# A graph layer's lone dense tiles: their statistics moved into the step ahead

**Profiler page.** One profiled execution on the slowest core, in us unless ns is written; L12 is line 12 of the kernel. 1 busy time (PEld: TensorE's weight loads), 2 busy tenths in 40 slices (PEclk: granted clock), 3 DMA queues, 4 the chain that ended last, 5 costly groups with the idle time before them and its releaser, 6 DMA issues.

```text
span 1930.9 us, 32188 instructions
## 1 busy us (share of the span) xinstructions
PE 1682.9 (87%) x8504; PEld 1343.3 (70%) x8504; DVE 1549.2 (80%) x5686; ACT 1145.1 (59%) x2662; POOL 1152.0 (60%) x1214
## 2 busy tenths in 40 slices
PE   7987889989989888988899888899988888888886
PEld 4666777777777777776677777777767666766675
DVE  8788999989999999999888888888755555655554
ACT  5656888888888888888566565565622222222221
POOL 4005777777777677774344444444257777777775
PEclk9998999999999999999999999999999999999998
DMA  5236999999999999999799999999766666666664
GB/s 158 77 104 213 331 339 338 331 325 337 352 331 337 333 337 336 335 341 325 263 334 327 321 328 319 331 331 328 264 208 194 204 196 194 198 201 194 195 197 126
DMA packets 212889, 522.87 MB, mean 271 GB/s; under 512 B 40520, under 2 KB 41953, under 8 KB 212582
## 3 DMA queue, kind: packets, MB, share of 16 engines
q1 hardware_dynamic: 144309, 367.78, 55.3%
q0 software_dynamic: 53856, 127.06, 22.5%
q10 hardware_dynamic: 14544, 25.97, 4.2%
HBM read 290.08 MB, written 233.96 MB: 271 GB/s over the span
## 4 chain that ended last, share of the span: by engine, by line
PE 24%; POOL 16%; issue 7%; DMA 2%; DVE 1%; ACT 0%; SPq 0%; POOLq 0%; DVEq 0%; ACTq 0%
PE bank L1185 11%; POOL out L580 8%; POOL msg L533 8%; PE pair L1201 6%; PE bank L1174 3%; DMA msg<-states,idx_slots 2%; PE bank L1181 1%; PE bank L1227 1%; PE bank L1230 1%; PE bank L1215 0%; DMA xin<-in_x 0%; PE bank L1220 0%; PE bank L1218 0%; DVE rows L798 0%; DMA rows<-states 0%
## 5 line engine op out<-in xcount | busy, mean ns | idle before, releaser
L1185 PE MATMUL bank<-W,hT 128*128 128x256 f32 x3136 | 745.6, 381 | 0.0
L1185 PEld LDWEIGHTS bank<-W,hT 128*128 128x128 f32 x3136 | 599.3, 191 | 87.0 <-issue 0.3
L533 POOL DMA_INDIRECT msg<-states,idx_slots x396 | 382.1, 965 | 366.5 <-PE pair L1201 208.5
L533 POOL DMA_INDIRECT xe<-in_x,idx_ends_sb x396 | 376.3, 950 | 121.4 <-issue 114.9
L998 ACT ACTIVATE msg<-pair 1x258 f32<-1x258 f32 x591 | 218.7, 370 | 385.3 <-DMA msg<-states,idx_slots 191.4
L1201 PE MATMUL pair<-msg,S 128*128 128x258 f32 x1188 | 371.0, 394 | 52.2 <-issue 44.8
L533 POOL DMA_INDIRECT vv<-node_table,idx_tab x198 | 187.8, 949 | 208.3 <-DMA node_table<-tab 123.5
L1201 PEld LDWEIGHTS pair<-msg,S 128*128 128x128 f32 x1188 | 205.6, 192 | 120.9 <-issue 97.2
L636 DVE TENSOR_TENSOR osb<-bank,xin 128x512 f32<-128x512 f32 x392 | 269.4, 687 | 23.1 <-PE bank L1185 21.3
L648 DVE BATCH_NORM_STATS2 st<-xin 128x6 f32<-128x256 f32 x784 | 274.1, 412 | 7.6 <-DMA xin<-in_x 7.5
L1174 PE MATMUL bank<-ident,xn 128*128 128x128 f32 x1568 | 210.4, 277 | 74.5 <-ACT xn L1014 74.5
(11 more groups left out here) (157 smaller groups left out, 1881.6 us busy)
## 6 DMA issues: line engine op xcount, KB each, us to landing
xin<-in_x SPq DMA_DIRECT2D x196, 512.0 KB
out<-osb SPq DMA_DIRECT2D x196, 512.0 KB
states<-vout SPq DMA_DIRECT2D x198, 258.0 KB, 4.9
rows<-states SPq DMA_DIRECT2D x198, 258.0 KB
states<-msg SPq DMA_DIRECT2D x99, 258.0 KB, 7.7
own_x<-xe ACTq DMA_DIRECT2D x99, 256.0 KB
xe<-own_x SPq DMA_DIRECT2D x99, 256.0 KB, 3.4
xe<-in_x,idx_ends_sb POOLq DMA_INDIRECT x396
```

Of the source, the lines that this page charges most:

```text
L533: pool.indirect_dma_start(out=to, out_offset=None, in_=table, in_offset=bass.IndirectOffsetOnAxis(ap=index, axis=0), bounds_check=bound, o ...
L1185: last = t.matmul(mm[k][:, j * D:(j + 1) * D], hT[:, d % 2, k, o:o + P], W123[:, c, :], start=False, stop=j == 1 and c == DC - 1)
```

**Starting point.**

- median of 3 runs: 1929.29 us (1928.2 to 1933.02)
- profiled execution, time: 1932.64 us
- profiled execution, span: 1930.9 us
- busy: PE, DVE, ACT, POOL: 87%, 80%, 59%, 60%
- first pass, 220 to 480 us: DVE, PE, ACT busy: 241.96, 233.12, 223.81 us of 260
- DMA there: mean busy share 1.00, 334 GB/s

**Task.**

```python
h = relu(layernorm(x))
for W, b in ((W1, b1), (W2, b2), (W3, b3)):      # on the edges and a loop at each node
    g = h @ W
    h = segment_sum(g[src] * norm[:, None], dst) + b   # norm = dinv[src] * dinv[dst]
x = x + h
h = relu(layernorm(x))
out = x + h @ Wsparse        # Wsparse[src, dst] = edge_weight, inside 256 x 256 only
```

**Change tried.** The lone step after every fifth edge step (`shared`) has no statistics and no chain of its own. Its tile (`beside`, d + 1) is loaded in the step ahead as the queue's order goes, has its four statistics taken there after the two other sets, and goes through that step's chain, which is 12 wide in place of 8 (the columns behind it shift by 4: 18 in all in place of 14). ScalarE normalises the tile in the lone step, from the columns of the chain ahead. To make room, some buffers used only early share memory with others.

```diff
-            return 14 if edge_pass(es[2]) == 1 else 12 if edge_pass(es[0]) == 1 else 4 if is_dense(d) else 0
+            return 18 if edge_pass(es[2]) == 1 else 16 if edge_pass(es[0]) == 1 else 4 if is_dense(d) else 0
+
+        def beside(e, d):
+
+            return d + 1 if edge_pass(e) == 1 and e % EVERY == EVERY - 1 else None
+
+        def shared(es, d):
+            return es == NO_EDGES and LEAD <= d < LEAD + STEPS + STEPS // EVERY and (d - LEAD) % (EVERY + 1) == EVERY
...
-                chain += width(now, d) > 0
+                chain += width(now, d) > 0 and not shared(now, d)
...
-                if is_dense(d):
+                if is_dense(d) and not shared(es, d):
                     load(d)
                 if edge_pass(es[4]) in (1, 2):
                     store_edges(es[4], edge_pass(es[4]))
                 if is_dense(back(d, 4)):
                     store(d - 4)
+                if beside(es[0], d):
+                    load(beside(es[0], d))
...
-                dense, added = is_dense(d), is_dense(back(d, 2))
-                n = 8 if k == 1 else 4 if dense else 0
+                dense, added = is_dense(d) and not shared(es, d), is_dense(back(d, 2))
+                other = beside(e, d)
+                n = 12 if other else 8 if k == 1 else 4 if dense else 0
+                if shared(es, d):
+                    hi = 0
...
                     for j in range(4):
                         last = v.bn_stats(st[:, 4 + j, :], xe[:, e % SLOTS, j, :])
+                if other:
+                    dve.wait_ge(x_ld[other % SLOTS], 16 * (other // SLOTS + 1))
+                    for j in range(4):
+                        last = v.bn_stats(st[:, 8 + j, :], xin[:, other % SLOTS, j, :])
...
-            def normalise(d, q, r):
+            def normalise(d, q, r, first=0):
 
 
                 act.wait_ge(tp_ready, 2 * d + 2)
-                chains[0] += 1
+                chains[0] += first == 0
                 act.wait_ge(nb_ready, chains[0])
                 for j in range(4):
-                    last = a.activation(xn[:, d % 2, j, :], xin[:, d % SLOTS, j, :], ACT.Relu, scale=rs(r)[:, j:j + 1],
-                                        bias=nb[:, q, j:j + 1])
+                    last = a.activation(xn[:, d % 2, j, :], xin[:, d % SLOTS, j, :], ACT.Relu, scale=rs(r)[:, first + j:first + j + 1],
+                                        bias=nb[:, q, first + j:first + j + 1])
...
-                if is_dense(d) and k != 1:
+                if shared(es, d):
+                    normalise(d, 1 - q, before[0], 8)
+                elif is_dense(d) and k != 1:
                     normalise(d, q, r)
+                before[0] = r
```

More of the change, by code:

```diff
@@ L83, in gnn @@
         iota = sb("iota", [P, HALF + 2], F16)
-        below = sb("below", [P, HT])
         W = [sb(f"W{k}", [P, DC, D]) for k in (1, 2, 3)]
@@ L99, in gnn @@
         olo = sb("olo", [P, RING, 2 * P], F16)
-        hist = sb("hist", [P, HI])
+        tables = sb("tables", [P, 3 * HI])
+        below = tables[:, 0:HT]
+        hist = tables[:, 2 * HI:3 * HI]
         rowsum = sb("rowsum", [P, DENSE])
-        tab = sb("tab", [P, DENSE, 4, 2])
+        tab = tables[:, 0:2 * HI].rearrange("p (s j k) -> p s j k", j=4, k=2)
         snat = sb("snat", [P, HT], I32)
@@ L124, in gnn @@
         prev_sb = sb("prev_sb", [P, STEPS, 2], I32)
-        col_sb = sb("col_sb", [P, TILES], I32)
-        last_sb = sb("last_sb", [1, TILES], I32)
         parted = sb("parted", [1, TILES])
@@ L134, in gnn @@
         weight = sb("weight", [P, STEPS, 2])
-        vv = sb("vv", [P, STEPS + 4, 14])
+        col_sb = weight.rearrange("p a k -> p (a k)").bitcast(I32)
+        last_sb = degs.rearrange("p a k -> p (a k)")[0:1, :].bitcast(I32)
+        vv = sb("vv", [P, STEPS + 4, 18])
         rs_dense = sb("rs_dense", [P, 2, 4])
@@ L144, in gnn @@
         hT = sb("hT", [P, 2, 2, 2 * DC * P])
[L146 to L154, removed]
+        st = sb("st", [P, 12, 6])
+        diff = sb("diff", [P, 12])
+        both = sb("both", [P, 12, 2])
+        square = sb("square", [P, 12])
+        sq = sb("sq", [P, 2, 18])
+        y = sb("y", [P, 18])
+        yy = sb("yy", [P, 18])
+        yyv = sb("yyv", [P, 18])
+        nb = sb("nb", [P, 2, 12])
         xe = sb("xe", [P, SLOTS, 4, D])
@@ L178, in gnn @@
         run = run_half[:, HI:HI + 2 * (P + DENSE)].rearrange("p (k n) -> p k n", k=2)
-        rs_edges = tab.rearrange("p s j k -> p (s j k)")[:, 0:(STEPS + 2) * 14].rearrange("p (e n) -> p e n", n=14)
+        rs_edges = tables[:, 0:(STEPS + 2) * 18].rearrange("p (e n) -> p e n", n=18)
         def rs(r):
@@ L555, in step @@
                     for u in range(2):
-                        gather(vv[:, e, 8 + 2 * u:10 + 2 * u], node_table, idx_tab[:, e, u:u + 1], tg_ld[p])
+                        gather(vv[:, e, 12 + 2 * u:14 + 2 * u], node_table, idx_tab[:, e, u:u + 1], tg_ld[p])
                     if e >= SLOTS:
@@ L669, in step @@
                     dve.wait_ge(ps_ready, 2 * e2 + 8 + 2)
-                    ins = v.tensor_scalar(vv[:, r, 12:14], pairs[e2 % 2][:, :, D + 1], 1.0 - EPS, None, ALU.add)
+                    ins = v.tensor_scalar(vv[:, r, 16:18], pairs[e2 % 2][:, :, D + 1], 1.0 - EPS, None, ALU.add)
                 if n:
@@ L716, in step @@
                 if k == 1:
-                    v.tensor_tensor(rs(r)[:, 4:6], rs(r)[:, 4:6], rs(r)[:, 8:12:2], ALU.mult).then_inc(scale_ready, 1)
+                    v.tensor_tensor(rs(r)[:, 4:6], rs(r)[:, 4:6], rs(r)[:, 12:16:2], ALU.mult).then_inc(scale_ready, 1)
                     dve.wait_ge(scale_ready, e + 1)
@@ L745, in step @@
                             osb[:, p3, u, :], mm[e3 % 2][:, u * D:(u + 1) * D],
-                            rs(j + 2)[:, 12 + u:13 + u], xe[:, p3, 2 + u, :], ALU.mult, ALU.add)
+                            rs(j + 2)[:, 16 + u:17 + u], xe[:, p3, 2 + u, :], ALU.mult, ALU.add)
                     last.then_inc(fin_ready, 1)
@@ L751, in slots_and_weights @@
             def slots_and_weights():
-                v.tensor_tensor(idx_slots[:, :, :], vv[:, 0:STEPS, 9:12:2], plain_rows[:, :, :], ALU.min).then_inc(slots_ready, 1)
-                v.tensor_scalar(degs[:, :, :], vv[:, 0:STEPS, 8:12:2], EPS, None, ALU.add).then_inc(slots_ready, 1)
+                v.tensor_tensor(idx_slots[:, :, :], vv[:, 0:STEPS, 13:16:2], plain_rows[:, :, :], ALU.min).then_inc(slots_ready, 1)
+                v.tensor_scalar(degs[:, :, :], vv[:, 0:STEPS, 12:16:2], EPS, None, ALU.add).then_inc(slots_ready, 1)
                 dve.wait_ge(slots_ready, 2)
@@ L771, in update @@
                     if e == STEPS:
-                        dinv = rs_edges[:, 2:STEPS + 2, 12:14]
+                        dinv = rs_edges[:, 2:STEPS + 2, 16:18]
                         v.tensor_tensor(inv_all[:, :, :], dinv, dinv, ALU.mult).then_inc(root_ready, 1)
@@ L796, in update @@
                     mine = hd if k == 1 else own
-                    scale = rs(e + 2)[:, 12 + u:13 + u] if k == 1 else inv_all[:, e % STEPS, u:u + 1]
+                    scale = rs(e + 2)[:, 16 + u:17 + u] if k == 1 else inv_all[:, e % STEPS, u:u + 1]
                     last = v.scalar_tensor_tensor(to, mine[:, p, u, 0:D + 1], scale, b[u][:, 0:D + 1], ALU.mult, ALU.add)
@@ L1023, in evac @@
                 a.activation(hT[:, d % 2, k, :], tp[k][:, :], ACT.Relu).then_inc(hT_ready, 1)
-            chains = [0]
+            chains, before = [0], [None]
             def step(es, d, c):
@@ L1072, in step @@
                         a.activation(to, xe[:, p, j, :], ACT.Relu, scale=rs(r)[:, 4 + j:5 + j], bias=nb[:, q, 4 + j:5 + j])
-                    a.activation(msg[:, p, :, D], rs(r)[:, 8:12:2], ACT.Copy).then_inc(norm_done, 1)
+                    a.activation(msg[:, p, :, D], rs(r)[:, 12:16:2], ACT.Copy).then_inc(norm_done, 1)
             act.wait_ge(s_const, 1)
```

**Predicted.** VectorE was taken to set the pace where edge sources and dense tiles run together. 1929 us plus 23 for the moved statistics and 23 for the load's stall made 1975 us, range 1944 to 2002.

**Outcome.** The edit cost 5.3% of the run time.

| | before | after |
|---|---|---|
| median | 1930.41 us (1928.2 to 1933.02, 4 runs) | 2034.38 us (2030.3 to 2040.45, 4 runs) |
| ratio after / before | | 1.0534, 95% interval 1.0514 to 1.0553 |
| profiled span | 1930.9 us | 2033.0 us |
| VectorE busy, whole kernel | 1549.2 us | 1530.2 us |
| first pass, 220 to 480 us: granted TensorE clock, DMA rate | 1.00, 334 GB/s | 0.93, 295 GB/s |

The kernel became 104 us slower, 5.5 us for each of the 19 lone steps, though VectorE has 19 us less to do. One group of five steps and a lone one, from the statistics that open it to the next such point, took 38.07 us before (501.35 to 539.42) and takes 44.60 us in the stretch read here (512.84 to 557.44). All of the loss is in the first pass: from the first to the last statistics of edge rows it is 751.4 us before and 853.0 us after.

What follows compares the result with a forecast made beforehand.

Steps and rivals of the forecast that it cites:

- the stall's term: Fifth step: VectorE waits about 1.2 us each time for the lone tile's load of 5 to 5.5 us, +23 us.
- The work taken from the lone step is worth almost nothing: Lone step: without its small operations VectorE just waits for TensorE, until about 543.9 instead of 544.04, gaining some 0.2 us.
- The prediction's rival: Lone step: slack on TensorE's path lets 19 times 2.6 us be saved, about 1880 us; chance of over 0.3% faster 0.13.
- The moved statistics delay that path: Step ahead: statistics before the bias delay the path by about 1.4 us, net +1.2 us per lone step, +23 us.
- the slower cycle empties the queues somewhat: Load queue: emptier queues land the lone tile's load in 5 to 5.5 us, against 7.6 us for stores.
- case of loads as slow as the stores: Lone tile's load: if it takes as long as stores on the same queue, 7.6 us, the kernel takes 2020 us.

**Why the prediction was wrong.**

The direction was right and the size was not: 1975 us were forecast, 1944 to 2002 at the outside, and 2034 were measured. The main cause of the loss is that VectorE, the engine that sets the pace, now waits for the lone tile's load in the middle of the step ahead: 52.1 us in 19 waits, and the pause that this makes on TensorE halves its clock, which costs some 22 us more. With the wait taken away (the statistics read from a tile that had landed) the kernel took 1955.85 us instead of 2034.38. Two steps of the prediction failed: the stall's term was sized at 23 us, and what the stall does to TensorE was left out.

- **The work taken from the lone step is worth almost nothing: right.** The prediction said that the lone step's end is set by bias, normalising, transposes and matmuls, so that nine small operations and a wait of 1.10 us for the square root would save only 0.2 us a step. With the lone step's chain moved and the tile's statistics left out altogether, the ratio to the kernel before was 1.0013 (0.9995 to 1.0032), and VectorE waited 3.39 us for TensorE at the lone step's last addition. The prediction's rival, by which this work and this wait are really saved and the time is about 1880 us, fell.
- **The moved statistics delay that path: right, in size too.** Forecast +23 us. With only the load's wait taken out of the change the ratio was 1.0119 (1.0089 to 1.0149), that is 23 us; with the statistics left out as well it was 1.0013. Four statistics that had run beside TensorE's work now run before the bias that releases it.
- **The load's stall: the mechanism was right, the term too small.** The prediction put the load at 5 to 5.5 us and the stall at 1.2 us, because "the slower cycle empties the queues somewhat". The load took 6.7 us (issue 538.36, statistics at 545.07), the stall averaged 2.7 us: 52 us instead of 23. As a middle value the estimate was good: the median over the loads of `xin` from 220 to 740 us was 5.5 us in the changed kernel. But the lone tiles' loads took 6.1 to 7.4 us. The queues do empty, at the wrong moment: while VectorE waited, the DMA engines were 0.97 busy at 322 GB/s; they fell to 0.59 only after the load had landed. With 52 us for the stall the prediction's sum is 2004 us, already above its range, which ended at 2002 although its own case of loads as slow as the stores stood at 2020. The wait added alone to the kernel before cost 3.3% (2.9 to 3.7), its 51.4 us in full and some more.
- **TensorE's clock: the step that was missing.** The prediction counted the stall as VectorE's time only. But ScalarE's square root waits for VectorE, the copies that TensorE needs stand behind the square root, and TensorE stands still for 4.06 us; behind that the granted clock is 0.50, 1.2 GHz in place of 2.4, and eight matmuls take 3.62 us instead of 1.89 on the way to VectorE's next addition. With the pause filled by 18 useless matmuls (3.93 us) they took 1.89 us again and the time fell from 2034.38 to 2008.66 us, the ratio from 1.0534 to 1.0418, which is 22 us (15 to 29 by the ends of the two intervals). VectorE's waits for TensorE fell by 26 us with it. With these 22 us the sum comes to 2026 of the 2034 us measured.

The Trainium skill describes the clock this way on the page TensorE: Matmul & The Clock Gate, section "What's actually happening": the throttled state is the default, and activity releases it. The trace agrees: the granted clock is 1.00 ahead of the pause, 0.50 in the window from 549.5 to 553 us in which TensorE works again, 0.91 over the window from 553 to 557.5 us and 1.00 from there to 575 us.

The loss of 5.3% divides into 1.2% for the later bias, 3.0% for the wait with the clock held up (1.0418 less 1.0119) and 1.2% for the clock (1.0534 less 1.0418). As these are differences of one row of runs, they add up by themselves; the test is whether each agrees with the waits in the traces. The clock's 22 us stand beside 26 us of waiting for TensorE that went. The wait's 3.0% are 58 us, against 48.0 us that VectorE waited for the lone tiles' loads in the filled kernel; in the two profiled executions alone the difference is 46 us (spans of 2000.2 and 1954.0 us). So whether the wait costs more than its length with the clock held up stays open, and so does what the filling itself costs. A load issued a whole step earlier should remove the second and third part, as the run without the wait suggests, but it needs a fifth buffer, which was not tried.

**What to carry to other kernels.**

Before moving work out of a step, look at what ends that step: if it ends on another engine's path, the work there was free, and in front of the operation that starts this path it is not. When a consumer is moved one step earlier, its load should be issued earlier too, or the wait for it counted in full; count the landing time by the queue as it is at that moment (6.6 us on average for the lone tiles here), and not by a middle value over the changed cycle (5.5 us). A stall of the engine in the lead also becomes a pause on TensorE, and the matmuls behind the pause can run at half speed.

**What the runs showed of the hardware.**

Useless work made the kernel faster: 18 matmuls nobody reads, in a pause of about 4 us, gave back 1.2%. The length of a pause does not tell in advance what comes behind it: in the kernel before with the wait alone added, one of 2.19 us was followed by eight matmuls in 1.89 us, one of 1.95 us by eight in 3.35 us. Behind the pauses of the changed kernel, 3.5 to 4.8 us, the matmuls were slow in 18 of 19 places. And one float32 matmul call of the program is two on TensorE: 20 calls showed as 40 matmuls in 8.53 us, 0.21 us each.
